# Causal attention on one core: score matmuls of diagonal tiles, cut strip by strip to the columns under the mask

**Profile.** The page is one execution under the profiler, slowest core; times in us unless marked ns, Lnnn a source line. Parts: engine busy times, 40 slices in busy tenths (PEclk is TensorE's granted clock), DMA queues, the critical chain, the costliest instruction groups (busy, mean ns, idle before and its releaser), DMA issues.

```text
span 246.2 us, 10075 instructions
## 1 busy us (share of the span) xinstructions
PE 232.0 (94%) x4278; PEld 120.7 (49%) x4278; DVE 216.0 (88%) x590; ACT 186.6 (76%) x368; POOL 105.1 (43%) x169
## 2 busy tenths in 40 slices
PE   6788798999999999999999999999999999999993
PEld 6355363244345456544555456545554555555352
DVE  6998589999999999999998999899999988996064
ACT  2177711379988996889879888998888889889951
POOL 5488839619357385492422043105400540152030
PEclk9999999999999999999999999999999999999999
DMA  6735577000212723440044004500740130010422
GB/s 187 250 123 181 184 214 208 13 4 7 68 67 75 208 69 111 152 136 4 4 157 129 4 3 139 150 3 13 241 122 4 45 91 3 5 44 4 136 85 85
DMA packets 15877, 22.94 MB, mean 93 GB/s; under 512 B 1988, under 2 KB 10564, under 8 KB 15832
## 3 DMA queue, kind: packets, MB, share of 16 engines
q1 hardware_dynamic: 15764, 22.29, 29.4%
q10 hardware_dynamic: 68, 0.02, 0.0%
HBM read 13.70 MB, written 8.39 MB: 90 GB/s over the span
## 4 chain that ended last, share of the span: by engine, by line
PE 76%; DVE 12%; ACT 4%; issue 3%; DMA 3%; POOL 2%; SPq 0%; POOLq 0%; DVEq 0%
PE psA L969 24%; PE psB L969 23%; PE psV L1041 22%; DVE prod L851 6%; DMA rest<-o_scratch 2%; PE psA L924 2%; POOL rstd L491 1%; DVE rest L864 1%; PE psB L957 1%; ACT ring L732 1%; DVE prod L813 1%; DMA o_scratch<-ot 1%; PE psA L1083 1%; PE psB L952 1%; DVE rot L820 1%
## 5 line engine op out<-in xcount | busy, mean ns | idle before, releaser
L851 DVE CUSTOM_DVE_ANT_0 prod<-psA,cmask 128x128 f32<-128x128 f32 (+7 forms) x256 | 178.0, 754 | 13.4 <-PE psA L969 12.2
L732 ACT ACTIVATE ring<-psB 128x512 f32<-128x512 f32 x288 | 153.7, 605 | 22.1 <-PE psB L969 19.0
L969 PE MATMUL psB<-qs,ks 128*32 128x512 bf16 (+3 forms) x1536 | 99.1, 327 | 0.1
L969 PE MATMUL psA<-ks,qs 128*32 128x512 bf16 (+3 forms) x1536 | 92.8, 327 | 2.8 <-DVE mx L851 2.5
L1041 PE MATMUL psV<-ring,va 128*32 128x512 f32 (+3 forms) x768 | 76.7, 487 | 0.3 <-POOL ring L576 0.3
L969 PEld LDWEIGHTS psB<-qs,ks 128*32 128x32 bf16 x1536 | 41.4, 96 | 47.2 <-ACT ring L732 21.6
L576 POOL TENSOR_SCALAR_AFFINE_SELECT ring<-ring 128x512 f32<-128x512 f32 x64 | 39.4, 634 | 43.0 <-ACT ring L732 42.8
L969 PEld LDWEIGHTS psA<-ks,qs 128*32 128x32 bf16 x1536 | 34.1, 96 | 37.5 <-DVE mx L851 20.2
L556 POOL CAST shifts<-mx 128x16 bf16<-128x16 f32 x16 | 3.1, 197 | 65.8 <-DVE mx L851 65.8
L1041 PEld LDWEIGHTS psV<-ring,va 128*32 128x32 f32 x768 | 22.3, 109 | 16.0 <-issue 7.6
L851 DVE DVE_READ_ACCUMULATOR2_ANT mx<- 128x1 f32 x256 | 21.2, 83 | 0.0
(11 more groups left out here) (98 smaller groups left out, 153.6 us busy)
## 6 DMA issues: line engine op xcount, KB each, us to landing
qs<-q_scratch SPq DMA_DIRECT2D x16, 288.0 KB
ks<-k_scratch SPq DMA_DIRECT2D x16, 288.0 KB
o_scratch<-ot SPq DMA_DIRECT2D x12, 256.0 KB, 2.3
q_scratch<-ot SPq DMA_DIRECT2D x20, 128.0 KB, 2.3
k_scratch<-ot SPq DMA_DIRECT2D x12, 128.0 KB, 2.1
x_sb<-x SPq DMA_DIRECT2D x4, 256.0 KB, 4.2
rope_sb<-rope SPq DMA_DIRECT2D x2, 512.0 KB, 6.4
rot<-o_scratch SPq DMA_DIRECT2D x3, 256.0 KB, 4.5
```

Source lines behind the costliest of these rows:

```text
L732: act.activation(ring[:, s % P_RING, k * HALF:(k + 1) * HALF], bank_b(e % B_RING), ACT.Exp)\
L851: last = dve.tensor_tensor_reduce(masked_scores[:, u % 2, at:at + w], psA[:, (u % 2) * SEQ + at:(u % 2) * SEQ + at + w], cmask[:, SEQ - w: ...
L969: mm = pe.matmul(psum[strip:strip + STRIP, at:at + size], keys[:, strip:strip + STRIP], queries, start=True, stop=True)
```

**Old kernel.**

| What | Value |
|---|---|
| time, median of 3 runs | 248.04 us (247.99 to 248.38) |
| span of the profiled execution | 246.2 us |
| TensorE matmuls busy | 232.0 us (94%) |
| VectorE busy | 216.0 us (88%) |
| ScalarE busy | 186.6 us (76%) |
| GpSimd busy | 105.1 us (43%) |
| chain that ended last, by engine | PE 76%, DVE 12%, ACT 4%, issue 3%, DMA 3%, POOL 2% |
| score matmuls (line 969) into psA and psB | 1536 and 1536 |

**Reference program.**

```python
xn = _layernorm(x)
Q, K, V = split_heads(xn @ wq.T), split_heads(xn @ wk.T), split_heads(xn @ wv.T)
Q, K = _rope(Q, THETA), _rope(K, THETA)
scores = jnp.einsum('bhqd,bhkd->bhqk', Q, K) / math.sqrt(8)
scores = jnp.where(jnp.triu(ones((N, N)), k=1), -jnp.inf, scores)
attn = jax.nn.softmax(scores)
out = jnp.einsum('bhqk,bhkd->bhqd', attn, V)
return x + merge_heads(out) @ wo.T + (xn @ CB.T) * (SCB / 127.0) + bias
```

**Patch.**

`score_tile` becomes two functions. On a tile that the diagonal crosses, `key_rows` (psA) streams for the strip that starts at column `strip` only the keys up to that strip's last query: 96, 64, 32 and 0 columns fewer for the four strips. `query_rows` (psB) leaves out the queries ahead of the strip's first key: 0, 32, 64 and 96 columns. The PSUM columns not written keep earlier contents; the readers and the masks are as before. Counts and order of instructions are unchanged.

```diff
--- before.py
+++ after.py
@@ -963,11 +963,20 @@
                 half, at = divmod(start, HALF)
                 return tensor[:, i % SLOTS, half, j, at:at + size]
 
-            def score_tile(psum, at, size, keys, queries):
+            def key_rows(psum, at, size, queries, keys, diagonal):
 
                 for strip in range(0, P, STRIP):
-                    mm = pe.matmul(psum[strip:strip + STRIP, at:at + size], keys[:, strip:strip + STRIP], queries,
+                    n = size - (P - STRIP - strip if diagonal else 0)
+                    mm = pe.matmul(psum[strip:strip + STRIP, at:at + n], queries[:, strip:strip + STRIP], keys[:, 0:n],
                                    start=True, stop=True)
+                return mm
+
+            def query_rows(psum, at, size, keys, queries, diagonal):
+
+                for strip in range(0, P, STRIP):
+                    n = strip if diagonal else 0
+                    mm = pe.matmul(psum[strip:strip + STRIP, at + n:at + size], keys[:, strip:strip + STRIP],
+                                   queries[:, n:size], start=True, stop=True)
                 return mm
 
             def scores(i, u):
@@ -981,7 +990,8 @@
                     at, w = unit_place(i, u, j)
                     for k in range(0, w, HALF):
                         size = min(HALF, w - k)
-                        mm = score_tile(psA, (u % 2) * SEQ + at + k, size, stack(qs, i, j, t * P, P), stack(ks, i, j, k, size))
+                        mm = key_rows(psA, (u % 2) * SEQ + at + k, size, stack(qs, i, j, t * P, P), stack(ks, i, j, k, size),
+                                      k + size == w)
                 mm.then_inc(a_filled, 1)
 
             def turn_maxima(i, hf, to):
@@ -1013,7 +1023,8 @@
                     pieces = [(0, 2 * k, 4 * hf + 2, 2 * P), (2 * P, 2 * k + 1, 4 * hf + 2, 2 * P)]
                 for col, j, b, q0 in pieces:
                     size = HALF - q0
-                    mm = score_tile(out_bank, col, size, stack(ks, i, j, b * P, P), stack(qs, i, j, hf * HALF + q0, size))
+                    mm = query_rows(out_bank, col, size, stack(ks, i, j, b * P, P), stack(qs, i, j, hf * HALF + q0, size),
+                                    kind != FULL)
                 mm.then_inc(b_filled, 1)
 
             def values(i, s):
```

**Predicted.** TensorE was taken to set the pace; of at most 10.2 us (256 pairs at 40 ns) about 40%, some 4 us, was to come off 248.04 us, giving 244.2 us, range 240.0 to 248.4.

**After the run.** Run time went down by 0.71%.

The changed kernel takes 246.58 us (median, 245.81 to 249.84) against 248.26 us for the kernel before, timed side by side in 20 runs each: ratio 0.9929, 95% interval 0.9906 to 0.9951. That is 1.7 us faster, where 3.8 us (248.04 to 244.2) were forecast. Runs of the changed kernel at a lower granted clock (0.986 to 0.993) took 0.8 to 3.4 us longer than the median of its 13 runs at 0.998 or more, 246.44 us.

What follows compares the result with a forecast made beforehand.

Steps and rivals of the forecast that it cites:

- the strips: On TensorE, a tile's four strips stream side by side; shortening them by 96, 64, 32 and 0 columns does nothing by itself.
- the pace: In the middle of the run TensorE sets the pace, busy for 30.00 of 30.00 us, so columns spared there can count.
- the pairing: A diagonal psA tile ends staggered and a later diagonal psB tile closes the stagger: 96 columns, or 40 ns, per pair.
- the ceiling: Over 32 pairs in each of 8 quads, 256 x 40 ns makes 10.2 us of gain at most.
- the 40%: Share of the 10.2 us on TensorE expected to come through as gain: about 40%, some 4 us.
- waits that level the strips: Each TensorE wait on VectorE or ScalarE evens the strips out again; a discount on the 10.2 us, not sized separately.
- clusters of one kind of tile: Diagonal psB tiles lie in clusters, and one without a stagger before it gains nothing; a discount not sized separately.
- little idle time in VectorE (13.4 us) and ScalarE (22.1 us): Idle before VectorE's maxima and ScalarE's exponentials, part of it pipeline filling, limits the gain; a discount not sized separately.
- The other side: Dependent strips or lost stagger gain nothing; exposed weight loads, some 8 ns at 256 diagonal psB tiles, make 250 us; slower 0.14.
- instructions to issue in order: On TensorE, in-order issue means a psB tile without a stagger before it gains nothing; not sized separately.

**Why the prediction was right about the strips and wrong about the pace and the size.**

**The main cause.** The change takes 9.0 to 10.2 us out of the stream of every 32-column strip of TensorE, and 7 to 8 us of that come back as idle time, most of it at waits of TensorE for the two engines that read its scores. In strip 3, the last of the four, the stream fell from 174.7 to 164.5 us and the idle time rose from 9.2 to 17.6 us; 7.1 us of that rise stand ahead of tiles whose buffer VectorE's maxima (from 3.2 to 8.2 us) or ScalarE's exponentials (from 1.3 to 3.4 us) freed only after the strip had run dry. In 3.8 us of the rise no strip streams; in the other 4.6 us another strip still does, so a strip that is ahead stands and loses its lead. With the maxima cut to half the columns and the exponentials too, in both kernels, the same edit gained 6.9 us (242.75 to 235.86 us) in place of 1.7 us (248.26 to 246.58 us).

**Right: the strips, the pairing and the ceiling.** The prediction held that a cut strip does nothing for its own tile, since the longest strip stays whole, and that cuts of 96, 64, 32, 0 columns in one kind of tile and 0, 32, 64, 96 in the other pay as a pair, at most 10.2 us. With both readers light, the first kind cut alone took 242.05 us and the second alone 242.47 us, against 242.75 us with none and 235.86 us with both (the last two on another chip, 0.8 us slower; from the first to the last psB tile 181.6, 182.3, 182.4 and 175.7 us). The Trainium skill, "TensorEngine Tiling (Array Packing)", Key Properties, says that tiles of the array operate independently and can load weights and multiply in parallel. The trace agrees: strip 0 of a later tile starts at 132.83 us, ahead of strips 2 and 3 of the earlier tile at 132.85 us and later.

**Wrong: that TensorE alone sets the pace.** The prediction read this from a busy time of 30.00 of 30.00 us. That figure is a union over four strips with modelled ends; counted by starts, each strip stood idle for 8.4 to 9.2 of 186.5 us already before the change, about half of it ahead of tiles whose buffer a reader freed late. The Trainium skill, "Perfetto Trace Analysis", Identifying the Most-Contended Engine, calls matmul busy share a poor measure of how close a kernel is to its roofline, because matmuls are pipelined. The case agrees: the stretch from 137 to 167 us shows 30.00 of 30.00 us before and after, while each strip in it was idle for 0.8 to 0.9 us before and for 2.0 to 2.3 us after. With both readers light the kernel before took 242.30 us at its lowest, against 248.41 us for the whole one on the same chip: some 6 us of its time were the readers' already.

**Wrong in size: the 40%.** The prediction took 40% of 10.2 us, some 4 us, and gave three discounts: waits that level the strips, clusters of one kind of tile, and little idle time in VectorE (13.4 us) and ScalarE (22.1 us). The first and the last ruled, and together they were priced too low: the two full readers made the waits, and at the waits the strips were levelled. What the clusters cost was not measured. From the first to the last maximum 189.0 us passed before, with 10.5 us in which VectorE was idle; after, 187.1 us and 9.2 us. Of the 10.5 us the edit took only 1.3 us: in between TensorE was itself waiting for VectorE or for ScalarE. 1.7 us of 10.2 us are 17%, not 40%.

**Two readers, one queue.** With the maxima alone made light the edit gained 3.3 us, with the exponentials alone some 2.3 to 2.7 us, with both 6.9 us. The first gain is 1.6 us over the 1.7 us of the whole kernels, the second 0.6 to 1.0 us, and both together 5.2 us: more than their sum. With half maxima TensorE's waits on ScalarE rose from 3.0 to 7.4 us by the edit; with half exponentials its waits on VectorE rose from 4.0 to 9.7 us. Whichever reader is left whole takes the time. The likely reason, which was argued and not tried, is the fixed order of work for TensorE: a wait for one reader also delays the tiles for the other.

**The other side did not come.** The prediction's way to a slower kernel was that short streams expose weight loads, some 8 ns at each of 256 tiles, about 2 us; no run shows the 8 ns. With both readers light the edit gave 6.9 us, so such a cost, if there is one, is smaller than the gain by far. Idle time of strip 3 that is not ahead of a late buffer rose from 4.7 to 6.0 us, and with both readers light from 3.3 to 5.2 us. That bounds the cost; what makes this rise was not measured by itself.

**What to carry to other kernels.**

Where one matmul is split into column strips, add up the columns of each strip over all tiles: where nothing else held TensorE back, the time here followed the fullest strip, so cuts have to be spread until every strip loses the same. Before pricing a saving on an engine that looks full, sum the idle time of the engines that read its output and ask who waits for whom in the gaps; here, with two readers both nearly full, the saving turned into waits on them, and relieving one handed the wait to the other. A busy time that unites overlapping matmuls can read 30.00 of 30.00 us with 2 us of idle time in each strip inside it.

**What the runs showed of the hardware that was not expected.**

The prediction took instructions to issue in order, and held from this that a psB tile (scores for ScalarE) without a stagger ahead of it gains nothing. Across strips the starts do not follow the program's order: in the changed kernel a psB matmul on strip 0 starts at 132.83 us, ahead of two matmuls of the preceding psA tile (scores for VectorE), on strips 2 and 3, at 132.85 us and later. The stagger between strips outlasts the tile that made it, passes through whole tiles and grows: strip 3 starts 0.09 us behind strip 0 in the psB tile at 130.96 us, 0.17 us behind in the one at 132.83 us and 0.25 us behind in the one at 134.80 us. A wait closes it: VectorE frees the buffer of the next psA tile at 135.17 us, and the four strips of that tile start within 0.04 us, from 135.23 us on.
